# Column-tiled logits, normalisation shared with GpSimd, and fp32 rows gathered further ahead in an attention and mixture-of-experts kernel

### What is the reference?

```python
x = L0_attn_x
xn = _layernorm(x, axis=-1)
# attention
z = softmax(einsum('bse,he->bsh', xn, W_A) * SCALING, axis=1)
zp = transpose(z, (0, 2, 1))
idx = (i - j) % S
roll = zp[:, :, idx] * tril
v = einsum('bse,fe->bsf', xn, W_V).reshape(B, S, H, D)
out = einsum('bhij,bjhd->bihd', roll, v).reshape(B, S, E)
attn = einsum('bse,fe->bsf', out, W_O) + b_O
# experts
probs = softmax(einsum('bsd,ed->bse', xn, router_w), axis=-1)
vals, idx = top_k(probs, 2)
for eid in range(8):
    w = sum(where(idx == eid, vals, 0), axis=-1)
    h = gelu(x_flat @ w1[eid].T, approximate=False)   # x_flat is xn, flat
    ffn = ffn + w[:, None] * (h @ w2[eid].T)
x = x + attn + ffn
```

### What does the change do?

- The logits have the four batches' 32 rows side by side in the partitions of one PSUM bank (psz), with the weights w_cat stationary and the turned x moving; a copy to SBUF and a transpose bring the router's part back to tokens in partitions. The maximum for the softmax over the sequence is read from psz without a turn.
- GpSimd normalises two of each group's four tiles; ScalarE the other two. The copies of x to the output start after groups 1, 3, 5 and 7.
- xn_table holds fp32 rows, written straight from x_normed. A tile's rows are gathered into one buffer (two before), split into bf16 halves in SBUF by ScalarE and VectorE, and turned by DMA from there. Gather n + 3 is issued in tile n; before, gather n + 2. From tile 31 on it is issued behind the scatter, and GpSimd waits for it.
- Tile 0's rows are turned by TensorE through PSUM bank 6.
- Tile 0 has no convolution unit; tiles 1 to 4 have two each, later tiles one, and the projections come one tile later.

```diff
-ROW = 2 * D + 2 * NE
+ROW = D + NE
...
-SH = 6
+SH = 5
...
-        xs = sb("x_sorted", [P, 2, 2, ROW], U16, zone)
+        xs = sb("x_sorted", [P, 2, ROW], F32, zone)
+        xh = sb("x_halves", [P, 2, 2, D], BF16, zone)
...
+        ps_x = bank6
...
         def conv_at(n):
-            if n < 4:
-                return [PC + 2 * n, PC + 2 * n + 1]
+            if n < 5:
+                return [PC + 2 * n - 2, PC + 2 * n - 1] if n > 0 else []
...
         def proj_at(n):
-            if n < 4:
-                return [0, 1] if n == 3 else []
-            late = LATE + 2
+            if n < 5:
+                return [0, 1] if n == 4 else []
+            late = LATE + 3
...
-                return [n - 2]
+                return [n - 3]
...
-                sp.wait_ge(hl_done, B * (g + 1))
-                k = B * (g % (NJ // 2))
-                sp.dma_start(xn_g[g, :, :, 0:2 * D], xh[2 * g // NJ][:, k:k + B].rearrange("p t l d -> p t (l d)").bitcast(U16)).then_inc(xn_out, 16)
-            sp.dma_start(xn_dram[TOK:TOK + PADROWS, :], zeros.bitcast(U16)).then_inc(pads_out, 16)
+                sp.wait_ge(xn_done, 2 * (g + 1))
+                sp.wait_ge(xnp_done, 2 * (g + 1))
+                sp.dma_start(xn_g[g, :, :, 0:D], xw[:, B * g:B * (g + 1), :]).then_inc(xn_out, 16)
+            sp.dma_start(xn_dram[TOK:TOK + PADROWS, :], zeros).then_inc(pads_out, 16)
...
             def x_turn(n):
-                sp.wait_ge(g_in[n % 2], 32 * (n // 2) + 32)
+                sp.wait_ge(xlo_done, n + 1)
...
-                                 xs[:, n % 2, m, 0:2 * D].bitcast(BF16), transpose=True).then_inc(xT_in[n % 2], 16)
+                                 xh[:, m].rearrange("p l d -> p (l d)"), transpose=True).then_inc(xT_in[n % 2], 16)
...
-                    sp.wait_ge(xT_in[n % 2], 32 * (n // 2) + 32)
+                    sp.wait_ge(xT_in[n % 2], 32 * ((n + 1) // 2))
...
-            x_turn(0)
...
         def _(pool):
...
-            def halves(t):
-                half = xh[2 * t // NT][:, t % (NT // 2)]
-                pool.wait_ge(xn_done, t + 1)
-                nc.gpsimd.tensor_copy(half[:, 0, :], xw[:, t, :]).then_inc(hl_hi, 1)
-                pool.wait_ge(hl_hi, t + 1)
-                nc.gpsimd.tensor_tensor(half[:, 1, :], xw[:, t, :], half[:, 0, :],
-                                        ALU.subtract).then_inc(hl_done, 1)
-            for t in range(NT):
-                halves(t)
-                if t >= NT // 2 and t % B == B - 1:
-                    pool.wait_ge(x_in[NJ - 1], 16)
-                    q = t // B - NJ // 2
-                    nc.gpsimd.dma_start(out_b[q], x_cp[q]).then_inc(x_out, 16)
+            def norm(t):
+                nc.gpsimd.tensor_scalar(xw[:, t, :], xw[:, t, :], rstd[:, t:t + 1], nmr[:, t:t + 1], ALU.mult,
+                                        ALU.add).then_inc(xnp_done, 1)
+            for g in range(NJ):
+                pool.wait_ge(coef_done, g + 1)
+                for t in range(B * g + 2, B * (g + 1)):
+                    norm(t)
+                if g % 2 == 1:
+                    pool.wait_ge(x_in[g], 16)
+                    nc.gpsimd.dma_start(out_b[g // 2], x_cp[g // 2]).then_inc(x_out, 16)
             def gather(n):
...
-                        out=xs[:, n % 2, m, :], out_offset=None, in_=xn_dram[:, :],
+                        out=xs[:, m, :], out_offset=None, in_=xn_dram[:, :],
...
-                    ).then_inc(g_in[n % 2], 16)
+                    ).then_inc(g_in, 16)
+            def next_rows(n):
+                pool.wait_ge(gate_done, n)
+                if n == 1:
+                    pool.wait_ge(xtp_done, 1)
+                else:
+                    pool.wait_ge(xlo_done, n)
+                gather(n)
             def tile(n, convs, projs):
...
-                if n + 2 < NTILE:
-                    pool.wait_ge(gate_done, n + 1)
-                    pool.wait_ge(xT_in[n % 2], 32 * (n // 2) + 32)
-                    gather(n + 2)
+                if n < MAYBE - 1:
+                    next_rows(n + 3)
...
+                    if n + 3 < NTILE:
+                        next_rows(n + 3)
+                        pool.wait_ge(g_in, 32 * (n + 4))
...
-                nc.gpsimd.dma_start(xn_w8[:, j, :, 2 * D:ROW], t8[:, B * j:B * (j + 1), :].bitcast(U16)).then_inc(w8_out, 16)
+                nc.gpsimd.dma_start(xn_w8[:, j, :, D:ROW], t8[:, B * j:B * (j + 1), :]).then_inc(w8_out, 16)
...
-            gather(1)
+            for n in range(1, 3):
+                next_rows(n)
...
+            def logits_out(h):
+                a.wait_ge(lg_done, NJ // 2 * (h + 1))
+                nc.scalar.activation(ez[:, h * S // 2:(h + 1) * S // 2], psz[:, h, :], ACT.Copy).then_inc(lgT_done, 1)
...
+            def x_hi(n):
+                if n == 0:
+                    a.wait_ge(xtp_done, 1)
+                    nc.scalar.activation(xT[:, 0, 0].rearrange("p k n -> p (k n)"), ps_x[:, :],
+                                         ACT.Copy).then_inc(xhi_done, 1)
+                else:
+                    a.wait_ge(g_in, 32 * (n + 1))
+                    if n > 1:
+                        a.wait_ge(xT_in[(n - 1) % 2], 32 * (n // 2))
+                    nc.scalar.activation(xh[:, :, 0, :], xs[:, :, 0:D], ACT.Copy).then_inc(xhi_done, 1)
...
-                for t in range(B * g, B * (g + 1)):
+                for t in range(B * g, B * g + 2):
...
-                if g == 6:
-                    a.wait_ge(lg_done, NT // 2)
+                if g == 5:
+                    logits_out(0)
+                if g == 7:
+                    a.wait_ge(lgt_done, 1)
...
+            logits_out(1)
...
-                if i == 10:
-                    a.wait_ge(xn_out, 16 * NJ)
...
+            x_hi(0)
...
+                if n + 2 < NTILE:
+                    x_hi(n + 2)
...
+            a.wait_ge(xn_out, 16 * NJ)
+            x_hi(1)
...
         def _(pe):
             def turn(i):
-                pe.wait_ge(xn_done, 2 * i + 2)
+                if i % 2 == 0:
+                    pe.wait_ge(xn_done, i + 2)
+                else:
+                    pe.wait_ge(xnp_done, i + 1)
...
-            def logits(i):
-                evac_wait(pe, i)
-                for t in (2 * i, 2 * i + 1):
-                    to = ps_lg[t // (NT // 2)][:, t % (NT // 2) * NP:(t % (NT // 2) + 1) * NP]
-                    for k in range(KD):
-                        ins = nc.tensor.matmul(to, xnT[:, i, (2 * (t % 2) + k) * P:(2 * (t % 2) + k + 1) * P],
-                                               wcat[:, k, :], start=(k == 0), stop=(k == KD - 1),
-                                               skip_group_check=True)
-                    ins.then_inc(lg_done, 1)
+            def logits(g):
+                evac_wait(pe, 2 * g)
+                evac_wait(pe, 2 * g + 1)
+                for k in range(KD):
+                    for b in range(B):
+                        ins = nc.tensor.matmul(psz[NP * b:NP * (b + 1), g // 4, g % 4 * P:(g % 4 + 1) * P],
+                                               wcat[:, k, :],
+                                               xnT[:, 2 * g + b // 2, (2 * (b % 2) + k) * P:(2 * (b % 2) + k + 1) * P],
+                                               start=(k == 0), stop=(k == KD - 1), skip_group_check=True)
+                ins.then_inc(lg_done, 1)
+            def logits_turn(h):
+                pe.wait_ge(lgT_done, h + 1)
+                for j in range(NJ // 2):
+                    ins = nc.tensor.transpose(ps_lg[h][:, j * P:(j + 1) * P],
+                                              ez[:, (h * NJ // 2 + j) * P:(h * NJ // 2 + j + 1) * P], ident)
+                ins.then_inc(lgt_done, 1)
...
-            def z_turn():
-                pe.wait_ge(lgA_done, 1)
-                pe.wait_ge(lgB_done, 1)
-                for j in range(NJ):
-                    ins = nc.tensor.transpose(psz[:, j // 4, (j % 4) * P:(j % 4 + 1) * P],
-                                              lgz[:, B * j:B * (j + 1), :].rearrange("p b n -> p (b n)"), ident)
-                ins.then_inc(ztp_done, 1)
...
+            def x_turn():
+                pe.wait_ge(g_in, 32)
+                for k in range(KD):
+                    for m in range(2):
+                        ins = nc.tensor.transpose(ps_x[:, k * TS + m * P:k * TS + (m + 1) * P],
+                                                  xs[:, m, k * P:(k + 1) * P], ident)
+                ins.then_inc(xtp_done, 1)
...
-                logits(2 * g - 2)
-                logits(2 * g - 1)
-            logits(NPAIR - 2)
-            logits(NPAIR - 1)
+                logits(g - 1)
+                if g == 6:
+                    logits_turn(0)
+            logits(NJ - 1)
+            logits_turn(1)
...
-                if i == 1:
-                    z_turn()
...
+            x_turn()
...
             def tile(n, convs, projs):
...
-                pe.wait_ge(xT_in[n % 2], 32 * (n // 2) + 32)
+                if n == 0:
```

(60 more changed lines are left out.)

### What does the profiler show before the change?

The page is one execution under the profiler, slowest core; times in us unless marked ns, Lnnn a source line. Parts: engine busy times, 40 slices in busy tenths (PEclk is TensorE's granted clock), DMA queues, the critical chain, the costliest instruction groups (busy, mean ns, idle before and its releaser), DMA issues.

```text
span 541.4 us, 13739 instructions
## 1 busy us (share of the span) xinstructions
PE 519.2 (96%) x4974; PEld 462.0 (85%) x4974; DVE 255.3 (47%) x523; ACT 248.0 (46%) x462; POOL 255.3 (47%) x237
## 2 busy tenths in 40 slices
PE   8999785999999999999999999999999999999993
PEld 7988674999899999999999999999999988888882
DVE  5849961444444444444444444444444444333431
ACT  4947651444344444444444444444444454333450
POOL 3999031443145526254626262546154644545643
PEclk9989997999999999999999999999999999999997
DMA  9578879999958797969897989798978766545743
GB/s 286 189 261 261 225 247 237 221 241 252 246 135 198 178 221 169 205 156 207 183 228 160 214 164 207 150 207 187 204 147 189 156 126 107 82 74 86 112 69 61
DMA packets 95136, 98.10 MB, mean 181 GB/s; under 512 B 43600, under 2 KB 74192, under 8 KB 94992
## 3 DMA queue, kind: packets, MB, share of 16 engines
q1 hardware_dynamic: 77088, 70.01, 49.0%
q0 software_dynamic: 17984, 27.18, 31.8%
HBM read 69.99 MB, written 22.45 MB: 171 GB/s over the span
## 4 chain that ended last, share of the span: by engine, by line
PE 89%; DVE 5%; DMA 3%; SPq 1%; issue 1%; POOL 0%; DVEq 0%; POOLq 0%
PE bank L724 33%; PE bank L749 11%; PE bank L751 11%; PE bank L750 11%; PE bank L643 6%; PE bank L706 6%; PE bank L646 3%; PE bank L582 3%; PE bank L655 2%; DMA toeplitz<-z_reversed 2%; PE bank L573 1%; PE bank L697 1%; DMA x_sorted<-xn_table,list 1%; DVE onehot_r L921 1%; SPq L325 0%
## 5 line engine op out<-in xcount | busy, mean ns | idle before, releaser
L411 POOL DMA_INDIRECT out<-y,list x68 | 112.8, 1658 | 173.0 <-DMA out<-attn_rows 87.7
L724 PE MATMUL bank<-xT_split,w1s 128*128 128x256 bf16 x1632 | 185.3, 273 | 1.0 <-DMA xT_split<-x_sorted 1.0
L724 PEld LDWEIGHTS bank<-xT_split,w1s 128*128 x1632 | 159.7, 98 | 20.0 <-issue 1.1
L548 ACT ACTIVATE gelu<-bank 128x512 f32<-128x512 f32 x136 | 81.2, 597 | 196.2 <-PE bank L724 196.2
L749 PE MATMUL bank<-w2s,gelu_hi 128*128 x544 | 148.2, 273 | 0.0
L751 PE MATMUL bank<-w2s,gelu_lo 128*128 x544 | 148.3, 273 | 0.0
L750 PE MATMUL bank<-w2s,gelu_hi 128*128 x544 | 148.2, 273 | 0.0
L987 DVE TENSOR_TENSOR gelu_lo<-gelu,gelu_hi 128x512 bf16<-128x512 f32 x136 | 94.3, 693 | 110.6 <-ACT gelu_hi L549 110.0
L390 POOL DMA_INDIRECT x_sorted<-xn_table,list x72 | 77.7, 1080 | 49.3 <-issue 25.3
L549 ACT ACTIVATE gelu_hi<-bank 128x512 bf16<-128x512 f32 x136 | 80.5, 592 | 0.0
L1004 DVE TENSOR_SCALAR y<-bank,gate 128x256 f32<-128x256 f32 x68 | 32.3, 482 | 80.8 <-PE bank L751 46.3
(11 more groups left out here) (124 smaller groups left out, 480.2 us busy)
## 6 DMA issues: line engine op xcount, KB each, us to landing
toeplitz<-z_reversed SPq DMA_DIRECT2D x32, 1024.0 KB, 6.7
w_stage<-w1T SPq DMA_DIRECT2D x16, 512.0 KB, 4.6
w_stage<-w2T SPq DMA_DIRECT2D x16, 512.0 KB, 4.8
x_normed<-x SPq DMA_DIRECT2D x8, 512.0 KB, 7.5
xn_table<-x_halves SPq DMA_DIRECT2D x8, 512.0 KB, 5.2
out<-attn_rows POOLq DMA_DIRECT2D x16, 256.0 KB
x_sorted<-xn_table,list POOLq DMA_INDIRECT x72, 4.4
xT_split<-x_sorted SPq DMA_TRANSPOSE x72
```

The lines of the kernel that those rows point to most:

```text
L411: nc.gpsimd.indirect_dma_start(out=out[:, :], out_offset=bass.IndirectOffsetOnAxis(ap=idt[:, 2 * n + m:2 * n + m + 1], axis=0), in_=y[:, m ...
L548: nc.scalar.activation(act[:, q % 2, :], ps_h[q][:, :], ACT.Gelu)
L724: ins = nc.tensor.matmul(o, w1s[:, e, wl, k, c * P:(c + 1) * P], xT[:, n % 2, xl, k, :], start=(k == 0 and wl + xl == 0), stop=(k == KD - ...
```

### How fast was the old version?

| | before |
|---|---|
| time, median of 3 (range) | 544.05 us (543.72 to 544.61) |
| the profiled execution's own time / its span | 543.24 us / 541.4 us |
| granted TensorE clock, mean | 0.984 |
| busy: TensorE / VectorE / ScalarE / GpSimd | 519.2 / 255.3 / 248.0 / 255.3 us |
| TensorE busy in 0 to 95 us / 95 to 460 us / 460 to 541.4 us | 82.7 / 364.4 / 72.2 us |
| DMA moved | 98.10 MB, mean 181 GB/s |
| TensorE's longest waits | Toeplitz load 5.8 us, first one-hots 2.9 us, first turned rows 1.0 us |
| TensorE's share of the chain that ended last | 89% |

### What was expected?

With TensorE taken as busy from 92.2 us on, the time was decided ahead of tile 0 and behind the last tile: 544.05 - 12.5 + 3 + 5 = 539.5, predicted as 539 us, range 533 to 544.

### Faster or slower?

Slower: a run takes 2.3% more time than it did.

| | before | after |
|---|---|---|
| time, median (range) | 544.01 us (543.72 to 544.90), 6 runs | 557.15 us (553.12 to 557.58), 6 runs |
| ratio to before, 95% interval | | 1.0229 (1.0203 to 1.0254) |
| the profiled execution's span | 541.4 us | 555.3 us |
| list ready / tile 0 begins / tile 0 ends | 68.0 / 80.6 / 102.5 us | 62.2 / 73.9 / 90.6 us |
| tile 30 ends | 500.1 us | 506.7 us |

The change makes the kernel 2.3% slower. The page after: busy times, the engines' shares of the chain that ended last (it is followed back only to 523.4 us, so the shares of the span are small), and three groups (busy, mean ns, idle before and its releaser). The last group answers to the earlier trace rows.

A forecast was written before the change was run, and what follows sets the result against it.

The forecast's parts named there:

- From 92.2 us on TensorE is busy almost without a gap, and the change leaves its work there as it is: Tile loop: TensorE's work stays unchanged, so the time is decided only ahead of tile 0 and behind the last tile.
- A faster front, 12.5 us less 3 us that come back: Up to tile 0: earlier routing and list, tile 0 at about 74.5; 12.5 us gained, 3 us given back at tile 1.
- the two owed convolutions: Convolution work moved out of tile 0 into later tiles, about 2.5 us still owed, counted within the 12.5 us gain.
- The 3 us: Tile 1: with one x_sorted buffer its rows are asked for only after tile 0's are turned; 3 us lost.
- The end, 5 us: Conditional last tiles: gathers behind the scatter and splits of unused rows cost 2 us before the last scatter, 3 us behind.
- The way to slower that was named: Front: early x copies fill DMA queues, one-hots wait for the table, no front gain; about 548 us, slower at 0.13.

### Why was the prediction wrong?

The main cause: on ScalarE the split of the rows two tiles ahead (into bf16 halves) stands in front of the copy of attn_outT, for which TensorE's output projection waits. The change takes 557.15 us (544.01 before); with the split alone moved behind that copy and the next (and VectorE's half of it likewise) it takes 545.58 us, 11.6 us less, and the tile loop falls from 416.1 to 402.7 us, where the kernel before needs 397.6. One unused copy of 0.61 us put at that place in the kernel before makes it 552.18 us, 8.2 us slower (543.95 in the same comparison), with nothing else of the change; its loop takes 404.8 us.

- "From 92.2 us on TensorE is busy almost without a gap, and the change leaves its work there as it is": this is the step that failed. The work stayed, but not its inputs' times. In an ordinary tile the attn_outT copy was done 0.25 us before the projection's first weight load, and the split puts it 0.52 us later: 13.6 us a tile instead of 13.3, about 7 us in all. On top of it come six tiles of 14.5 to 15.5 us, together 8.2 us. In five of them VectorE's y (the scaled result of the tile before) begins only 3.8 to 4.8 us into the tile, because it waits for additions to the output, and ScalarE's gelu and copy come late behind it; in the sixth the split itself waits 1.33 us for a DMA, and the copy stands behind it. The loop (from the end of tile 0 to the end of tile 30) lost 18.5 us, of which 3.1 are the two convolutions moved out of tile 0; the prediction had only these, at 2.5 us, and put no cost on the new work of ScalarE and VectorE in the loop.
- A faster front, 12.5 us less 3 us that come back: the shorter way to tile 0 was right, and the size came out in part by luck. The list was ready at 62.2 us (68.0 before), 5.8 us earlier and not 4, but tile 0 began 11.7 us behind it and not 10.5, so that its start at 73.9 us lies near the predicted 74.5 (80.6 before). It ended 11.9 us earlier, 8.8 us with the two owed convolutions (3.1 us). The 3 us were seen in the wrong place: tile 1 did not wait for its rows. TensorE waited 4.6 us inside tile 0, because ScalarE, waiting for tile 1's gather, let the gelu of tile 0 stand behind it. That was the first sign of the main cause.
- The end, 5 us: the right mechanism, and too small. From the end of tile 30 it took 48.6 us against 41.3, 7.3 us more. The prediction had 2 us before the last scatter and 3 us behind it; the runs show 5.6 us before it (38.5 us from the end of tile 30 to its issue, where it took 32.9) and 1.7 us behind it (10.1, where it took 8.4). The gathers behind the scatters, of rows for tiles that this input does not use, and the y that waits for their split, are in the chain that ended last; but a part of it is additions of the attention rows that come late, since GpSimd issues them behind a gather that waits for the split. With those additions first and nothing else changed the kernel took 552.4 us, and nearly all of the gain in its profile was at the end (44.0 us, 4.6 us less). With only the last gathers moved ahead of the scatters the end took 44.8 us, but the time stayed at 556.44 us, as the loop took 419.0 us.
- The way to slower that was named, DMA queues filled by the early copies of x: the copies did not take the front's gain, and the one-hots did not wait for the table. The list came 5.8 us earlier.

Corrected, the sum is -11.9 us (front) + 18.5 us (loop) + 7.3 us (end) = +13.9 us, the difference of the two spans (541.4 and 555.3 us). With the split behind, the last gathers ahead of the scatters and the additions ahead of the gathers, the kernel takes 534.93 us, 8.1 us under the kernel before of the same comparison (543.02): the change's parts are sound, and the order in which three engines take them up made it slow. Without the additions moved it takes 540.47 us and has three long tiles left, with them none, so late additions made those. What stays open is why the split's move alone, which left two long tiles of six (0.6 and 0.7 us over the others), also let y begin earlier. Nor was ScalarE's part of the move tried without VectorE's; the copy put into the kernel before speaks for ScalarE's.

The Trainium skill, PSUM — Partial Sum Buffer, section Engine vs sequencer instructions, says that the queues of ScalarE, VectorE and GpSimd are strict FIFO. The trace agrees: the gelu of tile 0, whose input was there, began at 81.39 us, behind a split that waited 6.71 us for its gather.

### What carries over to other kernels?

Where an engine works in program order, a new instruction's cost is not read from the engine's busy share, but from the slack of what stands behind it: here 0.25 us to spare against 0.52 us of new work made each ordinary tile 0.3 us longer, with ScalarE half idle. So work for a later tile goes behind everything for which the critical engine waits in this tile, above all when the new work itself waits for a DMA. And a loss of 0.3 us in one tile has to be counted out over the loop before a gain of 12 us at the front is taken for the result.

### What did the hardware show unexpectedly?

The logits with four batches side by side in the partitions of one bank ran over each other: a group's 16 instructions took 0.64 us, where the 16 that computed the same in the kernel before took 1.87 us. In the trace the 16 start in fours, 7 ns apart within a four, and the fours start 0.11 to 0.13 us apart; in the kernel before each but the second starts 0.11 us behind the one before it. The changed kernel, then the kernel before:

```profile
17.32 0.64 PE L614 MATMUL bank<-xnT,w_cat 128*32 128x128 f32 x16 [0.41 <-ACT xnT L462]
```

```profile
16.91 1.87 PE L582 MATMUL bank<-w_cat,xnT 128*128 128x32 f32 x16
```

The Trainium skill, TensorE: Matmul & The Clock Gate, Part 3, says that small matmuls placed in different tiles of the array, for column tiles by the group of 32 partitions in which the output starts, run concurrently; the starts 7 ns apart agree. And TensorE's short waits are seen on its weight loads rather than on its matmuls: between 150 and 440 us the changed kernel shows 9.3 us of waits in 7 cases for the matmuls of the projection, but 13.4 us in 21 cases for their weight loads, as a matmul's record lasts 0.27 us where the next one begins 0.11 us behind it, and so covers a short gap.
